# Perceiver block with two expert layers: up-products of the second in five 256-column pieces, a later Tanh, and one tie operation fewer in the first

### What does this kernel compute?

```python
x = x + _L0_xattn_ref(ctx_1024, _layernorm(x), mask, ...)      # 16 heads over 2048 context rows
x = x + _L0_attn_ref(_layernorm(x), ...)                       # squared-softplus attention
x = x + _L0_ffn_ref(_layernorm(x), ...)                        # experts, top 2 of 8
x = x + _L1_xattn_ref(_layernorm(x), ctx_1024)
x = x + _L1_attn_ref(_layernorm(x), ...)
x = x + _L1_ffn_ref(_layernorm(x), ...)                        # experts, top 1 of 8

# _L0_ffn_ref: the choice of experts
scores = softmax(x_flat @ router_w)
_, sel = top_k(scores + expert_bias[None, :], 2)               # the earlier expert wins a tie
top_scores = take_along_axis(scores, sel, axis=-1)

# _L1_ffn_ref
h = layernorm(x) * ln_gamma + ln_beta
shared_out = silu(h @ sw1.T) @ sw2.T                           # sw*, ew*: ternary weights
probs = softmax(h @ router_w.T)
top_prob, top_idx = max(probs), argmax(probs)                  # the earlier expert wins a tie
h1 = silu(einsum('btd,efd->ebtf', h, ew1))                     # 8 experts, 256 wide
eo = einsum('ebtf,edf->ebtd', h1, ew2)
return shared_out + sum over experts of eo * one_hot(top_idx) * top_prob
```

### What was edited?

In the first expert layer, two operations that build the keys for the choice of the top 2 become one: the score minus the second largest score plus a tiny number that falls with the expert's place; the constants become multiples of 2^-120. In the second, the four expert pairs and the shared expert get PSUM tiles and Silus of their own, in the order pair 0, pair 1, shared, pair 2, and pair 3 only after the first product is turned back. The operation that reduced the logits to their negated maximum goes; the maximum is taken from the 8-wide maximum, which VectorE computes anyway, and negated after the second `gated`. The Tanh moves behind four of the five Silus and reads the halved logits from SBUF. `g_t1` and `g_y` get two PSUM banks that nothing else uses at that time.

```diff
--- before.py
+++ after.py
@@ -176,8 +176,9 @@
               + ["f_hT", "f_log", "f_h0", "f_h1", "f_h2", "f_t0", "f_t1", "f_t2", "f_t3", "f_t4", "f_y"]
               + ["x_hT", "x_s0", "x_s1", "x_p0", "x_p1", "x_p2", "x_o0", "x_o1"]
               + ["e_hT", "e_qk", "e_value", "e_s0", "e_s1", "e_s2", "e_s3", "e_p0", "e_v", "e_p1", "e_p2", "e_o", "e_oT", "e_zT", "e_wo", "e_ff"]
-              + ["g_hT", "g_log", "g_h0", "g_h2", "g_h1", "g_t0", "g_t1", "g_t2", "g_t3", "g_t4", "g_y"])
+              + ["g_hT", "g_log", "g_h0", "g_h1", "g_h4", "g_h2", "g_t0", "g_h3", "g_t1", "g_t2", "g_t3", "g_t4", "g_y"])
 TAIL_NUMBER = {name: n for n, name in enumerate(TAIL_FILLS)}
+LAST_BANKS = {"g_t1": 6, "g_y": 5}
 LN_A, LN_F, LN_C, LN_E, LN_Z, LN_Z2, LN_G = range(7)
 DEFERRED = (LN_F, LN_C, LN_E)
 
@@ -365,7 +366,7 @@
         x_ready = sem("cross_attention_added")
         tail_full = sem("tail_full")
 
-        signalled = ["a_q", "a_k", "a_s0", "a_s1", "a_s2", "a_s3", "a_o", "f_log", "g_log", "x_s0", "x_s1", "e_s0", "e_s1", "e_s2", "e_s3"] + [f"{w}{i}" for w in ("f_h", "g_h") for i in range(4)]
+        signalled = ["a_q", "a_k", "a_s0", "a_s1", "a_s2", "a_s3", "a_o", "f_log", "x_s0", "x_s1", "e_s0", "e_s1", "e_s2", "e_s3"] + [f"{w}{i}" for w in ("f_h", "g_h") for i in range(5)]
         read = {name: sem(f"{name}_read") for name in TAIL_FILLS if name not in signalled}
         a_mask = sem("a_queries_masked")
         a_soft = sem("a_softplus_ready")
@@ -386,7 +387,8 @@
         g_max, g_tanh, g_silu, g_u, g_shared = sem("g_half_negmax"), sem("g_tanh"), sem("g_silu"), sem("g_silu_gated"), sem("g_shared_silu_scaled")
         x_done = sem("x_finished")
 
-        freed = {"a_o": (a_out, 1), "f_log": (f_exp, 1), "g_log": (g_tanh, 1), "g_h2": (g_silu, 3), "g_h0": (g_silu, 2), "g_h1": (g_silu, 5)}
+        freed = {"a_o": (a_out, 1), "f_log": (f_exp, 1), "g_h0": (g_silu, 1), "g_h1": (g_silu, 2),
+                 "g_h4": (g_silu, 3), "g_h2": (g_silu, 4), "g_h3": (g_silu, 5)}
         for i in range(4):
             freed.update({f"a_s{i}": (a_soft, i + 1), "a_q": (a_mask, 1), "a_k": (a_keys, 1)})
             freed.update({f"e_s{i}": (e_att, i + 1)})
@@ -464,6 +466,8 @@
 
             if name in ATTENTION_BANK:
                 return ATTENTION_BANK[name]
+            if name in LAST_BANKS:
+                return LAST_BANKS[name]
             return (TAIL_NUMBER[name] - TAIL_NUMBER["a_proj"] + ATTENTION_BANK["a_proj"]) % TB
 
         def bank(name):
@@ -795,7 +799,7 @@
             def start(name):
 
                 earlier = [m for m in TAIL_FILLS[:TAIL_NUMBER[name]] if bank_number(m) == bank_number(name)]
-                if name not in FIRST_IN_BANK:
+                if name not in FIRST_IN_BANK and name not in LAST_BANKS:
                     before = earlier[-1]
                     pe.wait_ge(*(freed[before] if before in freed else (read[before], 1)))
                 return bank(name)
@@ -1027,15 +1031,19 @@
             full(mm(start("g_log")[:, 0:E], hT, router1))
             tl_wait_done(pe, setup_fill("w1T", 4))
             tl_wait_done(pe, setup_fill("w2T", 4))
-            for i in (0, 2, 1):
-                tl = start(f"g_h{i}")
+
+            def expert_pair(n):
+                tl = start(f"g_h{n}")
                 for half in range(2):
-                    if i == 2:
+                    if n == E // 2:
                         last = mm(tl[R * half:R * half + R, 0:P], hT[:, 0:R], w1T[:, 2 * E + half, :])
                     else:
-                        c = 512 * (2 * i + half)
-                        last = mm(tl[R * half:R * half + R, :], hT[:, 0:R], w1q[:, c:c + 512])
+                        c = 512 * (2 * (n // 2) + half) + 256 * (n % 2)
+                        last = mm(tl[R * half:R * half + R, 0:256], hT[:, 0:R], w1q[:, c:c + 256])
                 full(last)
+
+            for n in (0, 1, 4, 2):
+                expert_pair(n)
 
             def turned_back(n):
                 tl = start(f"g_t{n}")
@@ -1053,6 +1061,7 @@
                 return last
 
             turned_back(0)
+            expert_pair(3)
             turned_back(1)
             total = start("g_y")
             pair_out(0)
@@ -1297,12 +1306,12 @@
             act.copy(hT[:, 0:R], filled(act, "e_zT")[:, 0:R]).then_inc(read["e_zT"], 1)
             silu_set()
             turn(12, 15)
-            tl = filled(act, "g_log")
-            act.wait_ge(g_max, 1)
-            act.activation(sc8[:, 1, :], tl[:, 0:E], ACT.Tanh, bias=st[:, 0:1], scale=0.5).then_inc(g_tanh, 1)
-            for name, c, m in (("g_h0", 0, 256), ("g_h0", 256, 256), ("g_h2", 1024, P), ("g_h1", 512, 256), ("g_h1", 768, 256)):
-                tl = filled(act, name)
-                act.activation(W0[:, c:c + m], tl[:, c % 512:c % 512 + m], ACT.Silu).then_inc(g_silu, 1)
+            for n in (0, 1, 4, 2, 3):
+                m = 256 if n < E // 2 else P
+                act.activation(W0[:, 256 * n:256 * n + m], filled(act, f"g_h{n}")[:, 0:m], ACT.Silu).then_inc(g_silu, 1)
+                if n == 2:
+                    act.wait_ge(g_max, 1)
+                    act.activation(sc8[:, 1, :], sc8[:, 2, :], ACT.Tanh, bias=st[:, 0:1]).then_inc(g_tanh, 1)
             for n in (1, 2, 4):
                 m = 256 if n < E // 2 else P
                 act.copy(W2[:, 256 * n:256 * n + m], filled(act, f"g_t{n}")[:, 0:m]).then_inc(read[f"g_t{n}"], 1)
@@ -1584,8 +1593,7 @@
             dve.wait_ge(c_bias, 1)
             link(dve.scalar_tensor_tensor(sc8[:, 3, :], ebias[:, :], st[:, 1:2], sc8[:, 1, :], ALU.mult, ALU.add))
             link(dve.max(sc8[:, 4, :], sc8[:, 3, :]))
-            link(dve.scalar_tensor_tensor(sc8[:, 5, :], sc8[:, 3, :], sc8[:, 4, 1:2], earlier_by_pair[:, :], ALU.is_ge, ALU.mult))
-            link(dve.scalar_tensor_tensor(sc8[:, 5, :], sc8[:, 3, :], sc8[:, 4, 1:2], sc8[:, 5, :], ALU.is_gt, ALU.add))
+            link(dve.scalar_tensor_tensor(sc8[:, 5, :], sc8[:, 3, :], sc8[:, 4, 1:2], earlier_by_pair[:, :], ALU.subtract, ALU.add))
             link(dve.max(sc8[:, 2, :], sc8[:, 5, :]))
             dve.wait_ge(f_score, 1)
             link(dve.scalar_tensor_tensor(sc8[:, 4, :], sc8[:, 5, :], sc8[:, 2, 1:2], sc8[:, 0, :], ALU.is_ge, ALU.mult))
@@ -1699,15 +1707,14 @@
             tl = filled(dve, "g_hT")
             done(dve.tensor_scalar(hT.rearrange("p (c q) -> p c q", c=2), tl[:, 0:R].unsqueeze(1).to_broadcast([P, 2, R]), cols[:, 4:5], cols[:, 5:6], ALU.mult, ALU.add), "g_hT")
             tl = filled(dve, "g_log")
-            link(dve.tensor_scalar(sc8[:, 2, :], tl[:, 0:E], 0.5, None, ALU.mult))
-            dve.tensor_reduce(st[:, 0:1], sc8[:, 2, :], AX.X, ALU.max, negate=True).then_inc(g_max, 1)
+            done(dve.tensor_scalar(sc8[:, 2, :], tl[:, 0:E], 0.5, None, ALU.mult), "g_log")
             link(dve.max(sc8[:, 4, :], sc8[:, 2, :]))
             link(dve.scalar_tensor_tensor(sc8[:, 5, :], sc8[:, 2, :], sc8[:, 4, 0:1], earlier_first[:, :], ALU.is_equal, ALU.mult))
-            link(dve.max(sc8[:, 4, :], sc8[:, 5, :]))
+            link(dve.max(sc8[:, 0, :], sc8[:, 5, :]))
             for half in range(2):
                 rows = slice(R * half, R * half + R)
                 keys = sc8[rows, 5, :].rearrange("p (a b c) -> p a b c", a=2, b=2)[:, :, half, :]
-                ins = dve.tensor_scalar(sc8[rows, 3, 0:E // 2].rearrange("p (a c) -> p a c", a=2), keys, sc8[rows, 4, 0:1], None, ALU.is_equal)
+                ins = dve.tensor_scalar(sc8[rows, 3, 0:E // 2].rearrange("p (a c) -> p a c", a=2), keys, sc8[rows, 0, 0:1], None, ALU.is_equal)
             link(ins)
 
             def gated(n):
@@ -1718,6 +1725,7 @@
 
             gated(0)
             gated(1)
+            dve.tensor_scalar(st[:, 0:1], sc8[:, 4, 0:1], -1.0, None, ALU.mult).then_inc(g_max, 1)
             copy_out("g_t0", W2[:, 0:256], bank("g_t0")[:, 0:256])
             gated(2)
             gated(3)
@@ -1857,8 +1865,8 @@
     con[p, P + R + p // 8 % HG] = np.float32(8 ** -0.5)
     con[p[0:R], P + R + HG + p[0:R] // 32] = 1.0
     con[:, P + R + HG + RG:P + R + HG + RG + E] = (E - np.arange(E)) / (2.0 * E)
-    con[0:R, P + R + HG + RG + E:] = (E - np.arange(E)) / (2.0 * E)
-    con[R:, P + R + HG + RG + E:] = (E - (np.arange(E) ^ 1)) / (2.0 * E)
+    con[0:R, P + R + HG + RG + E:] = (E - np.arange(E)) * 2.0 ** -120
+    con[R:, P + R + HG + RG + E:] = (E - (np.arange(E) ^ 1)) * 2.0 ** -120
     n = np.arange(2 * P) - (P - 1)
     far = np.maximum(np.abs(n), 1).astype(np.float32) / np.float32(8)
     large = 8 + (np.log(far) / np.float32(np.log(16.0)) * np.float32(8)).astype(np.int32)
```

### What does the profiler show before the change?

How to read it: one execution, slowest core, us unless ns; L and a number is a source line. 1 busy time by engine, 2 the same in 40 slices (tenths; PEclk the granted TensorE clock), 3 DMA queues, 4 the chain that set the end, 5 groups by cost and what they waited for, 6 DMA issues and landing times.

```text
span 211.9 us, 3900 instructions; the slowest of 8 cores (211.8 to 212.1 us)
## 1 busy us (share of the span) xinstructions
PE 200.2 (95%) x1309; PEld 149.3 (70%) x1309; DVE 166.4 (79%) x452; ACT 148.8 (70%) x282; POOL 66.7 (31%) x90
## 2 busy tenths in 40 slices
PE   7899979999999999999999999999999989998993
PEld 2476757688788888888888888888766465675542
DVE  2699959668899789899789899989865466697572
ACT  3568647986789879999879789798736184255540
POOL 4153992399830266520365420000010111100300
PEclk9999999999999999999999999999999999999999
DMA  5999976000000000000193000000040000000000
GB/s 57 307 272 99 308 256 201 2 2 0 0 0 3 2 0 3 2 0 0 21 295 108 0 2 0 5 0 0 0 114 0 3 2 0 3 0 3 0 0 6
DMA packets 7090, 10.99 MB, mean 52 GB/s; under 512 B 768, under 2 KB 4512, under 8 KB 6944
## 3 DMA queue, kind: packets, MB, share of 16 engines
q1 hardware_dynamic: 6640, 10.38, 18.3%
q10 hardware_dynamic: 432, 0.38, 0.7%
HBM read 10.72 MB, written 0.03 MB: 51 GB/s over the span
## 4 chain that ended last, share of the span: by engine, by line
PE 77%; DVE 9%; ACT 5%; DMA 3%; issue 3%; POOL 1%; SPq 0%; POOLq 0%; DVEq 0%; ACTq 0%
PE ps_s L528 26%; PE ps_o L528 24%; PE mx L528 19%; PE setup L528 5%; DMA xf<-in_ctx 3%; DVE stats L1369 2%; ACT wvo L1098 1%; DVE arena L1648 1%; ACT prob L1150 1%; ACT L1175 1%; DVE mv L1375 1%; DVE Ql L1426 1%; DVE xf L1383 1%; POOL lrs L1844 1%; ACT arena L1273 0%
## 5 line engine op out<-in xcount | busy, mean ns | idle before, releaser
L1150 ACT ACTIVATE prob<-ps_s,maskb 128x512 f32<-128x512 f32 x68 | 46.9, 690 | 5.9 <-PE ps_s L528 4.9
L1156 ACT CAST probh<-prob 128x512 fp32r<-128x512 f32 x68 | 42.2, 620 | 9.9 <-PE ps_o L528 7.9
L1433 DVE CUSTOM_DVE_ANT_0 junk<-mx,maskrow 128x512 bf16<-128x512 f32 x64 | 41.8, 688 | 7.3 <-PE mx L528 7.2
L454 POOL TENSOR_TENSOR probl<-prob,probh 128x512 fp32r<-128x512 f32 x25 | 32.2, 1294 | 23.2 <-ACT probh L1156 23.2
L454 DVE TENSOR_TENSOR probl<-prob,probh 128x512 fp32r<-128x512 f32 x42 | 31.2, 748 | 2.6 <-ACT probh L1156 2.2
L528 PE MATMUL ps_s<-Ql,xTh 128*128 128x512 f32 x68 | 27.4, 403 | 0.6 <-ACT prob L1150 0.4
L528 PE MATMUL mx<-xTh,Qh 128*128 128x512 f32 (+1 forms) x80 | 26.6, 392 | 0.3
L528 PE MATMUL ps_s<-Qh,xTl 128*128 128x512 f32 x68 | 26.8, 394 | 0.0
L528 PE MATMUL ps_s<-Qh,xTh 128*128 128x512 f32 x68 | 26.8, 394 | 0.0
L528 PE MATMUL ps_o<-probl,xh 128*128 128x512 f32 x63 | 25.5, 405 | 0.0
L528 PE MATMUL ps_o<-probh,xl 128*128 128x512 f32 x63 | 24.7, 392 | 0.0
(11 more groups left out here) (357 smaller groups left out, 353.1 us busy)
## 6 DMA issues: line engine op xcount, KB each, us to landing
w2q<-in_w SPq DMA_DIRECT2D x1, 1152.0 KB, 14.0
xf<-in_ctx SPq DMA_DIRECT2D x2, 512.0 KB, 7.9
xf<-in_ctxT SPq DMA_DIRECT2D x1, 1024.0 KB, 5.7
wkT<-in_ctx SPq DMA_DIRECT2D x1, 1024.0 KB, 6.1
wsq<-in_squares SPq DMA_DIRECT2D x1, 652.0 KB, 9.1
prob<-in_swiglu_out SPq DMA_DIRECT2D x1, 576.0 KB, 4.9
arena<-in_Wkv SPq DMA_DIRECT2D x1, 512.0 KB, 10.9
arena<-in_Wout SPq DMA_DIRECT2D x1, 512.0 KB, 12.3
```

The lines of the kernel that those rows point to most:

```text
L454: eng.tensor_tensor(probl[:, n % 3, :], prob[:, n % 3, :], probh[:, n % 3, :].bitcast(F32), ALU.subtract).then_inc(s_pl[low_engine(n)], 1)
L1150: act.activation(prob[:, n % 3, :], ps_s[n % 2][:, :], ACT.Exp, bias=maskb[:, i:i + 1]).then_inc(s_exp, 1)
L1156: act.copy(probh[:, n % 3, :], prob[:, n % 3, :]).then_inc(s_ph, 1)
L1433: mx_done(dve.tensor_tensor_reduce(junk[:, MX_NUMBER[step] % MXB, :], mx[:, :], maskrow[:, 512 * c:512 * c + 512], 1.0, -3.0e38, ALU.add, ...
```

### How long did it take before?

| what | value |
|---|---|
| time before, median of 3 | 215.17 us (214.93 to 215.48) |
| span of the profiled execution, slowest core | 212.1 us by the table of cores (211.9 on the page) |
| spans of the 8 cores | 211.8 to 212.1 us |
| mean granted TensorE clock | 0.998 to 1.000 |
| TensorE matmuls busy | 200.2 us, 95% |
| VectorE busy | 166.4 us, 79% |
| ScalarE busy | 148.8 us, 70% |
| last operation of VectorE ends | 209.8 us |

### Did it help?

The edit hardly moved the run time (-0.22%).

| | before | after |
|---|---|---|
| time, median of the 22 executions taken beside each other | 214.99 us (214.88 over the 19 in the ratio) | 214.35 us |
| ratio after to before, 95% interval | | 0.9978 (0.9969 to 0.9987) |
| spans of the 8 cores in the profiled execution | 211.8 to 212.1 us | 211.2 to 212.8 us |
| from the logits' matmul of the second expert layer to the end of VectorE's last operation | 7.65 us | 7.85 us |
| time of an execution minus the longest span of its cores | 2.43 us on average (27 executions, 1.78 to 2.93) | 1.85 us (22 executions, 1.76 to 1.93) |

Three of the 22 executions before ran in a slower state of the chip, at 234.3 to 237.4 us, and the ratio leaves them out.

The account below looks back on a forecast made before the run. The prediction took TensorE to set the end in the second expert layer; nothing gained in the first and 0.1 us in the second, off 215.17 us, gave 215.05 us, in a range of 214.6 to 215.5 us.

Parts of the forecast that it names:

- what lies outside the span was held constant: Time between core spans and measured time: the prediction names no change there; its only gain is 0.1 us inside the span.
- The sum: Both expert layers together: nothing from the first, 0.1 us gained in the second, of 215.17 us.
- the starting point: Time of the kernel before that the prediction started from: 215.17 us.
- The first expert layer gains nothing.: First expert layer: VectorE's chain ends about 0.26 us earlier but waits for the first Silu, ending at 171.12 us; no gain.
- The first product is turned back from about 204.45 us, against 204.60, as one reduction fewer brings the mask earlier.: Second expert layer: dropping the reduction moves VectorE's chain by 0.08 to 0.16 us; first gated product ends near 204.3 us.
- Pair 3's up-products fill an idle time of 0.45 us, so that the down-products start 0.1 us earlier.: Second layer, TensorE: 0.53 us of up-products move into roughly 0.45 us idle; down-products start near 205.5 us, against 205.59.
- The late Tanh, the negation and pair 3's Silu fall into slack.: Second expert layer, behind the first down-products' start: TensorE stays busy to the end, so these three operations cost nothing.
- The way to the other side: Second layer: late VectorE copy and pair 3 ahead of pair 1 delay down-products 0.3 us; 215.9 us; slower: chance 0.07.

### Why was the prediction wrong?

**The main cause.** The prediction summed a chain inside the span and got 0.1 us gained. The kernel gained about 0.47 us (ratio 0.9978), and all of it, and more, lies outside the span: the time of an execution above its longest core span fell from 2.43 to 1.85 us, while the second expert layer got 0.20 us longer. With only the second layer's part made, the two were measured beside the kernel before: 0.60 us less outside, 0.25 us more inside. What brings it is neither the work of the split nor its order, but instructions added to TensorE's program; the split adds 8 weight loads and 8 matmuls. When five matmuls of zeros with 512 columns, 54 us before the end of the span, were made twelve with 208 columns (seven loads and seven matmuls more, 64 columns fewer) and nothing else was changed, the kernel took 0.9956 of its time and stood 1.80 us above its span, against 2.51 us beside it. When eight such matmuls were left out of the changed kernel, so that it had as many TensorE instructions as before, it stood 2.40 us above its span and took 1.001. The number alone is no rule: where the instructions stand matters too, as said below.

**The step that failed for the time: what lies outside the span was held constant.** The sum carried over the whole of the time before except for 0.1 us inside the span, so what lies between the spans and the measured time stood in it at no change, without a reason. It fell by about 0.6 us. The profile before showed a span of 212.1 us beside times of 214.9 to 215.5 us. A second part of the miss is the starting point: the prediction took 215.17 us, the median of three executions, and the 19 taken beside the changed kernel that the ratio counts have 214.88 us. That the kernel came out faster, as forecast, is luck, since the layer from which the gain was to come got longer.

**What happens there.** In the kernel before, code is still fetched after the last instruction of the span: 16 KB at 213.7 us, where the span ends at 211.9 us (on record for four of the eight cores). In the changed kernel the last fetch is at 207.5 to 209.2 us on the eight cores, under the last down-products. In the five kernels that had it there, ahead of the end, the time was on average 1.80 to 1.85 us above the span, and in the three that had one on record behind the span on one to four cores (the kernel before, the first layer's part alone, and the change with eight zero matmuls fewer), 2.37 to 2.52 us. The Trainium skill, Runtime: NRT & Kernel Launch, section Instruction fetch mechanics, says that an engine's instructions come in blocks of 16 KiB, 256 instructions, that its sequencer fetches the next while it executes the current one, that markers at the block boundaries are put in by the runtime, and that the cost of crossing one is "mostly hidden". The traces agree with the block's size (10 packets with 0.16 MB on that queue before, 11 with 0.18 MB after) and with the hiding in mid-program: in the kernel before, the last fetch inside the span was at 193.7 to 194.6 us on five cores and at 196.4 to 196.5 us on three, and from the first expert layer to the last layer all took 31.5 us. Behind the end of the program a fetch goes with 0.6 us of time; whether it costs that time is open.

**What stays open.** The fetch as the mechanism is not proved. Seven matmuls of zeros behind TensorE's last one also brought the time to 1.85 us above the span, without a fetch in the record at either place, and sixteen there did not (2.33 us, with four of twelve executions at the low value), though sixteen behind the last one of the changed kernel left it at 1.84 us. So where in its program the instructions stand matters too, no count of them fits all runs, and what the chip does between its last instruction and the end of the measured time is not in the trace. The record doesn't show either on which core the time ends: the difference to the longest span is that core's excess only if the longest span ends last.

**The first expert layer gains nothing.** Right. The operation left; VectorE's chain, forecast to end 0.26 us earlier, ended 0.06 us earlier (1.42 us after the start of the table load against 1.48), since it now waited 0.25 us for GpSimd's weights; then it waited 0.44 us for the Silu, against 0.39 before. From the table load to the first product it is 1.86 us in both, and with this part alone the ratio is 1.001 (0.9993 to 1.0027).

**The first product is turned back from about 204.45 us, against 204.60, as one reduction fewer brings the mask earlier.** Right in place and nearly in size. The reduction that left gave 0.07 us, and the turning back starts 2.37 us after the logits, against 2.47 in the chain before (2.44 in its timeline) and 2.32 in the sum.

**Pair 3's up-products fill an idle time of 0.45 us, so that the down-products start 0.1 us earlier.** This step of the sum failed too, and with it the sign of what the span does: the last layer got 0.20 us longer where 0.1 us shorter was forecast. TensorE's rows in the timeline before are these:

```profile
204.57 0.41 PE L1044 MATMUL mx<-con,arena 128*128 128x128 f32 x2
...
204.84 0.41 PE L1044 MATMUL ps_s<-con,arena 128*128 128x128 f32 x2
...
205.59 0.66 PE L528 MATMUL mx<-w2q,arena 128*64 128x128 f32 x8 [0.34 <-DVE arena L1547]
```

From the first turning back (`L1044`, the first row) to the first down-products (the last row) it is 1.02 us, and in them TensorE stands still for 0.34 us, not 0.45. After the change the same way takes 1.28 us without a gap: 0.33 us from the first turning back to pair 3, 0.59 us from pair 3 to the second turning back (0.53 in the sum), 0.36 us from there to the down-products (starts at 205.04, 205.37, 205.96 and 206.32 us). That is 0.26 us more, and the turning back that starts 0.07 us earlier gives part of it back, so the down-products start 0.19 us later. With pair 3 before the first turning back, and the rest of the change kept, the turning back came 0.05 us later, the down-products 0.28 us earlier, and the layer was 0.09 us shorter than before the change. So the 0.1 us of the prediction is about what the change gives without moving pair 3.

**The late Tanh, the negation and pair 3's Silu fall into slack.** Right. With pair 3 early the Tanh and the negation stand where the change put them, 2.58 and 2.40 us after the logits, and the layer is shorter than before. Pair 3's Silu runs at 206.07 us in the changed kernel, and from the first turning back to the last down-product nothing but TensorE's own work is on the chain.

**The way to the other side.** The prediction named pair 3 ahead of product 1 on TensorE as the way to a slower kernel, with the down-products 0.3 us later. Inside the span this is what happened, with 0.19 us, and by pair 3 alone: the copy was not late by the negation, but waited 0.27 us for TensorE.

### What carries over to other kernels?

When a chain of less than half a microsecond is at stake, set the time of each execution beside its longest span first: what lies between them moved by 0.6 us here when TensorE's program got a few instructions longer or shorter, whether they did any work or not, and it is worth looking for the last fetch of code in the DMA view behind the end of the span. Work moved into a wait of an engine fits only if the wait is sized from the start of what precedes it to the start of what follows, with the pieces already in it taken off at the pace that they show there. A part of a change can be judged by a stretch that repeats to 0.02 us on eight cores, even where the whole time can't tell.

### What did the runs show of the hardware?

- A fetch of 16 KB of code on record behind the last instruction of the span goes with about 0.6 us of time in no engine's record. In the kernels with such a fetch on some cores (the kernel before, the first layer's part alone and the change with eight zero matmuls fewer) the difference between time and longest span was anything from 1.75 to 3.23 us. It was 1.75 to 1.98 us in all executions of six kernels without one (the change, its second part alone, the change with pair 3 early, the change with sixteen zero matmuls at the end, the kernel before with seven more of them early or at the end). The exception is the kernel before with sixteen at the end: no such fetch is on record, and the difference was 1.75 to 2.93 us.
- Fourteen TensorE instructions that compute nothing, put 54 us before the end of the span, made the kernel 0.44% faster (0.28 to 0.59%), twice what the change itself did; 0.71 us of these 0.94 us lie outside the spans.
- All spread of the spans arises ahead of the first scores: that point is reached 34.6 to 37.2 us into the span over the cores and kernels profiled, and from there on each stretch repeats to a few hundredths of a microsecond on every core. In the profiled execution of the change the cores reach it 34.7 to 36.3 us in, which is the whole reason that its spans run from 211.2 to 212.8 us.
